# Decay exponents from a broadcast row and a per-partition bias on ScalarE instead of a TensorE matmul, in a Mamba-style mixer

### What is the reference?

```python
dt = jax.nn.softplus(dt + dt_bias)
A = -jnp.exp(A_log)
def step(h, ins):
    x_t, B_t, C_t, dt_t = ins
    dA = jnp.exp(A * dt_t)[..., None, None]
    h = dA * h + B_t[..., :, None] * x_t[..., None, :]
    y_t = jnp.einsum('bhnp,bhn->bhp', h, C_t) + D_param[None, :, None] * x_t
    return (h, y_t)
y = _rms(y, inner_norm_w)
y = y * jax.nn.silu(z)
out = y @ out_proj_w.T
return x + out * RES_MULT
```

### Which lines change?

The exponent is no longer made by a matmul. ScalarE computes relu(cum[s] - cum[t]) for each head in one instruction, from a row of cum broadcast to all partitions (a new 256 KB load in each slot) and a bias in each partition, a column of cum. For this, `decays` stores cum in another layout and also transposed (`cum_t`: 128 tokens on partitions, 16 tiles, 48 heads, by 16 transposes on TensorE), in 12 stores; the high and low parts of cum and the tables are gone. In the mixer, VectorE computes the gate's low part `g_lo` behind the taps and z instead of ahead of them; the output weights' low halves are made in slot 1 instead of slot 2, and in slot 2 TensorE applies them at the end of the slot instead of before the chunk's y.

```diff
@@ decays, sync
-            sp.wait_ge(hi_ready, 1)
-            sp.dma_start(d["cum"][0], cum_hi[:, :].bitcast(F32)).then_inc(stored, 16)
-            sp.wait_ge(lo_ready, 1)
-            sp.dma_start(d["cum"][1], cum_lo[:, :].bitcast(F32)).then_inc(stored, 16)
+            sp.wait_ge(cum_ready, 1)
+            for g in range(GROUPS):
+                sp.dma_start(d["cum"][g].rearrange("t (h c) -> h t c", h=GH),
+                             cum[g * GH:(g + 1) * GH, :].rearrange("h (t c) -> h t c", c=P)).then_inc(stored, 16)
             sp.wait_ge(exp_ready, 1)
             for g in range(GROUPS):
                 sp.dma_start(d["ecum"][g].rearrange("t (h c) -> h t c", h=GH),
                              soft[g * GH:(g + 1) * GH, :].rearrange("h (t c) -> h t c", c=P)).then_inc(stored, 16)
-            sp.wait_ge(stored, 16 * (2 + GROUPS))
+            sp.wait_ge(turned_copied, 2)
+            for g in range(GROUPS):
+                sp.dma_start(d["cum_t"][g], cum_t[:, :, g * GH:(g + 1) * GH]).then_inc(stored, 16)
+            sp.wait_ge(stored, 16 * 3 * GROUPS)
@@ decays, tensor and scalar
+                if b == 1:
+                    pe.wait_ge(cum_ready, 1)
+                    for i in range(2):
+                        for t in range(TILES // 2):
+                            at = (i * TILES // 2 + t) * P
+                            last = pe.transpose(p_ct[i][:, t, :], cum[:, at:at + P], k["ident"][0:HEADS, 0:HEADS])
+                        last.then_inc(turned, 1)
-                    act.activation(cum_hi[:, :], cum[:, :], ACT.Identity).then_inc(hi_ready, 1)
+                if b == 1:
+                    for i in range(2):
+                        act.wait_ge(turned, i + 1)
+                        act.activation(cum_t[:, i * TILES // 2:(i + 1) * TILES // 2, :], p_ct[i][:, :, :], ACT.Identity
+                                       ).then_inc(turned_copied, 1)
@@ decays, vector
-            dve.wait_ge(hi_ready, 1)
-            dve.tensor_tensor(cum_lo[:, :], cum[:, :], cum_hi[:, :], ALU.subtract).then_inc(lo_ready, 1)
@@ mixer, sync
-            def load_rows(g, s):
-
-                wait(sp, d_done, 16, g, s)
...
+            def load_cum(g, s):
+
+                of = d["cum"][g + s // SLOTS, s % SLOTS].partition_broadcast(P)
+                wait(sp, relu_done, 16, g, s)
+                sp.dma_start(cum_row[:, :, :].rearrange("p h c -> p (h c)"), of).then_inc(cum_in, 16)
+
+            def load_cum_columns(g, half_of):
+
+                at = slice(half_of * SLOTS // 2, (half_of + 1) * SLOTS // 2)
+                of = d["cum_t"][g, :, at, :]
+                wait(sp, relu_done, 16, g, (half_of - 1) * SLOTS // 2)
+                sp.dma_start(cum_col[:, at, :], of).then_inc(col_in[half_of], 16)
...
                 if -1 <= s and exists(g, s + 2):
-                    load_rows(g, s + 2)
+                    load_cum(g, s + 2)
+                if s == 1:
+                    load_cum_columns(g, 1)
+                if s == 9 and exists(g, SLOTS):
+                    load_cum_columns(g + 1, 0)
                 if 0 <= s and exists(g, s + 1):
                     load_e(g, s + 1)
@@ mixer, tensor
             def body(g, s):
-                if exists(g, s + 1):
-                    wait(pe, relu_done, 16, g, s + 1)
-                    wait(pe, rows_in, 48, g, 3 * (s + 2), 16)
-                    pe.matmul(p_d[:, :, :], k["cols"][:, :], k["rows"][:, :].rearrange("r (h t) -> r h t", h=GH),
-                              start=True, stop=True).then_inc(d_done, 1)
...
                     if s == 2:
                         wait(pe, w_hi_done, 6, g, 6)
-                        last = split_products(p_o[:, :], (y_hi, w_hi, rounded), (y_lo, w_hi, rest),
-                                              (y_hi, w_lo, (w_lo_done, 6, g, 6)))
+                        split_products(p_o[:, :], (y_hi, w_hi, rounded), (y_lo, w_hi, rest), more=True)
...
+                if s == 2:
+                    split_products(p_o[:, :], (y_hi, w_lo, (w_lo_done, 6, g, 6)), begun=True).then_inc(o_done, 1)
@@ mixer, scalar
                 if exists(g, s + 1):
-                    wait(act, d_done, 16, g, s + 2)
+                    at = (s + 1) % SLOTS
+                    wait(act, cum_in, 16, g, s + 2, 16)
+                    wait(act, col_in[at * 2 // SLOTS], 1, g, (s + 1) // SLOTS + 1, 16)
                     wait(act, y_mm, 16, g, s)
-                    act.activation(m_t[:, (s + 1) % 2, :, :], p_d[:, :, :], ACT.Relu, scale=-1.0).then_inc(relu_done, 1)
+                    for h in range(GH):
+                        ins = act.activation(m_t[:, (s + 1) % 2, h, :], cum_row[:, h, :], ACT.Relu, scale=-1.0,
+                                             bias=cum_col[:, at, h:h + 1])
+                    ins.then_inc(relu_done, 1)
@@ mixer, vector
-                if exists(g, s - 1):
-                    wait(dve, ghi_done, 16, g, s)
-                    wait(dve, o_done, 16, g, s - 3)
-                    dve.tensor_tensor(g_lo[:, (s - 1) % 2, :, :], gate[:, :, :], g_hi[:, (s - 1) % 2, :, :],
-                                      ALU.subtract).then_inc(glo_done, 1)
-
-                if s == 2:
-                    for n in range(2):
-                        weight_lo(g, n)
-
...
+                if exists(g, s - 1):
+                    wait(dve, ghi_done, 16, g, s)
+                    wait(dve, o_done, 16, g, s - 3)
+                    dve.tensor_tensor(g_lo[:, (s - 1) % 2, :, :], gate[:, :, :], g_hi[:, (s - 1) % 2, :, :],
+                                      ALU.subtract).then_inc(glo_done, 1)
...
-                if exists(g, s - 2):
...
+                if exists(g, s - 2) and s != 2:
+                    add_output(g, s)
+                if s == 1:
+                    weight_lo(g, 0)
...
+                if s == 1:
+                    weight_lo(g, 1)
+                if s == 2:
+                    add_output(g, s)
```

More of the change, by code:

```diff
@@ L305, in decays @@
         cum = sb("cum", [HEADS, TOKENS])
-        cum_hi = sb("cum_hi", [HEADS, TOKENS], F32R)
-        cum_lo = sb("cum_lo", [HEADS, TOKENS], F32R)
+        cum_t = sb("cum_t", [P, TILES, HEADS])
         tri = sb("tri", [P, P])
@@ L313, in decays @@
         sum3, s3, inv3, den = (sb(n, [P, 3]) for n in ("sum3", "s3", "inv3", "den"))
-        rows_f = soft[0:10, 0:GH * P]
-        cols_f = soft[0:10, GH * P:GH * P + P]
         p_proj = [ctx.enter_context(nc.psum_tensor(f"p_bcd{i}", [P, SEQ], F32)) for i in range(2)]
@@ L320, in decays @@
         p_mean = ctx.enter_context(nc.psum_tensor("p_mean", [P, 512], F32))
+        p_ct = [ctx.enter_context(nc.psum_tensor(f"p_ct{i}", [P, TILES // 2, HEADS], F32)) for i in range(2)]
         loaded, biases = sem("bd_loaded"), sem("bd_biases")
@@ L325, in decays @@
         cb_done, cb_masked, bt_done, bt_copied = sem("bd_cb"), sem("bd_cbm"), sem("bd_bt"), sem("bd_btc")
-        cum_ready, hi_ready, lo_ready, stored = sem("bd_cum"), sem("bd_hi"), sem("bd_lo"), sem("bd_stored")
-        exp_ready, zeroed = sem("bd_exp"), sem("bd_zeroed")
+        cum_ready, stored = sem("bd_cum"), sem("bd_stored")
+        exp_ready, turned, turned_copied = sem("bd_exp"), sem("bd_turned"), sem("bd_turnedc")
         keep_in = sem("bd_keep")
@@ L336, in _ @@
             for to, of in ((ones, d["ones"]), (tri[:, :], d["tri"]),
-                           (rows_f, d["rows"]), (cols_f, d["cols"]),
                            (k["d_chan"][:, :], d["D"])):
@@ L350, in _ @@
                              soft[g * GH:(g + 1) * GH, :].rearrange("h (t c) -> h t c", c=P)).then_inc(stored, 16)
-            sp.wait_ge(stored, 16 * (2 + GROUPS))
+            sp.wait_ge(turned_copied, 2)
+            for g in range(GROUPS):
+                sp.dma_start(d["cum_t"][g], cum_t[:, :, g * GH:(g + 1) * GH]).then_inc(stored, 16)
+            sp.wait_ge(stored, 16 * 3 * GROUPS)
         @block.gpsimd
         def _(pool):
-            pool.memset(k["rows"][:, :].bitcast(F32), 0.0).then_inc(zeroed, 1)
-            pool.memset(k["cols"][:, :].bitcast(F32), 0.0).then_inc(zeroed, 1)
             pool.memset(k["y_acc"][:, :], 0.0)
@@ L412, in _ @@
             act.wait_ge(evicted_a, BATCH)
-            act.wait_ge(consts, 3)
             act.activation(soft[:, :], dt_pre[:, :], ACT.Abs).then_inc(steps_a, 1)
@@ L430, in _ @@
                                ).then_inc(bt_copied, 1)
+                if b == 1:
[3 more added lines that the diff above has]
+                                       ).then_inc(turned_copied, 1)
         @block.vector
         def _(dve):
-            dve.wait_ge(loaded, 5 * 16)
+            dve.wait_ge(loaded, 3 * 16)
             dve.tensor_copy(k["ident_b"][:, :], k["ident"][:, :]).then_inc(consts, 1)
-            dve.wait_ge(zeroed, 2)
-            dve.tensor_copy(k["rows"][0:10, :], rows_f).then_inc(consts, 1)
-            dve.tensor_copy(k["cols"][0:10, :], cols_f).then_inc(consts, 1)
```

(42 more changed lines are left out.)

### Where does the old version spend its time?

One profiled execution on the slowest core, in us unless ns is written; L12 is line 12 of the kernel. 1 busy time (PEld: TensorE's weight loads), 2 busy tenths in 40 slices (PEclk: granted clock), 3 DMA queues, 4 the chain that ended last, 5 costly groups with the idle time before them and its releaser, 6 DMA issues. The chain is left out here.

```text
span 1699.9 us, 33969 instructions
## 1 busy us (share of the span) xinstructions
PE 1507.9 (89%) x8882; PEld 1089.5 (64%) x8882; DVE 1380.3 (81%) x2956; ACT 1042.7 (61%) x2312; POOL 427.6 (25%) x441
## 2 busy tenths in 40 slices
PE   4467999999999999999999999999999997189998
PEld 1256777777767777677776777767777775044443
DVE  5844888888888888888888888888888885888886
ACT  3633666666666666576665766656656563178786
POOL 4330221222212222122221222212222121054452
PEclk9989999999999999999999999999999998599999
DMA  9612222221222222222222221222212212600000
GB/s 295 216 39 75 65 76 72 72 86 60 73 70 73 86 60 76 75 66 85 60 78 73 67 84 60 79 73 64 86 60 74 78 49 79 253 7 19 19 25 32
DMA packets 74936, 133.50 MB, mean 79 GB/s; under 512 B 11780, under 2 KB 23694, under 8 KB 72920
## 3 DMA queue, kind: packets, MB, share of 16 engines
q1 hardware_dynamic: 73512, 127.93, 23.4%
q0 software_dynamic: 1280, 4.20, 0.9%
HBM read 116.22 MB, written 15.86 MB: 78 GB/s over the span
## 5 line engine op out<-in xcount | busy, mean ns | idle before, releaser
L714 PE MATMUL p_proj<-x_hi,wi_hi 128*128 128x512 f32 x768 | 218.1, 406 | 23.6 <-DVE conv L970 13.5
L966 DVE SCALAR_TENSOR_TENSOR conv<-p_proj,half,conv 128x511 f32<-128x511 f32 (+2 forms) x288 | 214.9, 746 | 7.5 <-ACT conv L858 0.7
L714 PE MATMUL p_proj<-x_lo,wi_hi 128*128 128x512 f32 x768 | 211.8, 398 | 0.0
L714 PE MATMUL p_proj<-x_hi,wi_lo 128*128 128x512 f32 x768 | 211.0, 396 | 0.0
L1039 POOL TENSOR_TENSOR y_acc<-y_acc,sq 128x256 f32<-128x256 f32 x192 | 179.3, 934 | 101.6 <-ACT sq L843 94.1
L943 DVE TENSOR_TENSOR g_lo<-gate,g_hi 128x256 fp32r<-128x256 f32 x192 | 81.7, 426 | 145.8 <-ACT g_hi L840 145.8
L714 PEld LDWEIGHTS p_proj<-x_hi,wi_hi 128*128 128x128 f32 x768 | 139.7, 190 | 75.3 <-DVE conv L970 34.3
L873 ACT ACTIVATE th_x<-conv 128x512 f32<-128x512 f32 x96 | 60.7, 632 | 206.2 <-DVE conv L970 206.1
L1056 POOL TENSOR_TENSOR h_dec<-h_next,e_row 128x256 f32<-128x256 f32 x96 | 69.8, 727 | 404.7 <-DVE h_next L1018 404.7
L1056 POOL TENSOR_TENSOR h_dec<-h_first,e_row 128x256 f32<-128x256 f32 x48 | 31.8, 662 | 543.9 <-DVE c_dec L1011 543.9
L824 ACT ACTIVATE m_t<-p_d 128x512 f32<-128x512 f32 x192 | 114.0, 594 | 88.3 <-PE p_d L722 66.8
(11 more groups left out here) (187 smaller groups left out, 3184.7 us busy)
## 6 DMA issues: line engine op xcount, KB each, us to landing
e_row<-ecum_scratch SPq DMA_DIRECT2D x192, 256.0 KB, 3.3
w_raw<-in_w_ffn SPq DMA_DIRECT2D x12, 1024.0 KB, 8.1
stage<-in_w_in SPq DMA_DIRECT2D x48, 256.0 KB, 3.5
stage<-in_w_ffn SPq DMA_DIRECT2D x48, 256.0 KB, 3.6
cols<-cum_scratch SPq DMA_DIRECT2D x384, 2.0 KB
stage<-in_w_out SPq DMA_DIRECT2D x24, 256.0 KB, 2.8
tern_scratch<-piece SPq DMA_DIRECT2D x48, 128.0 KB, 1.8
tern<-tern_scratch SPq DMA_DIRECT2D x12, 512.0 KB, 5.8
```

The costliest lines, as they stand in the source:

```text
L714: last = pe.matmul(out, w[c], x[c], start=(p == 0 and c == 0), stop=(p == len(passes) - 1 and c == len(w) - 1))
L966: dve.scalar_tensor_tensor(out=cv[:, back:], in0=p_proj[j % 2][:, 0:SEQ - back], scalar=half[:, 6 * j + tap:6 * j + tap + 1], in1=cv[:, ba ...
```

### How fast was the old version?

| | before |
|---|---|
| median of 3 runs | 1697.71 us (1693.85 to 1702.05) |
| profiled execution | 1701.68 us, span 1699.9 us |
| TensorE matmul (PE) busy | 1507.9 us, 89% |
| VectorE (DVE) busy | 1380.3 us, 81% |
| ScalarE (ACT) busy | 1042.7 us, 61% |
| GpSimd (POOL) busy | 427.6 us, 25% |
| DMA | 133.50 MB, 79 GB/s, queue 1 busy 23.4% |

### Did it help?

Slower: a run takes 1.5% more time than it did.

The changed kernel takes 1722.96 us (median; 1720.52 to 1730.11) where the kernel before took 1698.12 us beside it: ratio 1.0154, 95% interval 1.0114 to 1.0193. It is slower by 24.8 us. The forecast was 1690 us, 8 us less than before, with a range up to 1742; the time lies inside the range, but the change went the other way.

What follows compares the result with a forecast made beforehand. The prediction took TensorE to bound the mixer, with the stores' price in the decays stage: 1698 - 84 (mixer) + 76 (stores) = 1690 us, range 1645 to 1742; faster 0.46, within half a per cent 0.19, slower 0.35.

Steps and rivals of the forecast that it cites:

- 84 us less in the mixer: Mixer: p_d removed, less waiting for the output weights' low halves, VectorE's g_hi wait filled; about -84 us.
- 76 us more for the stores: End of the decays stage: 12 new cum_t stores of 16-byte pieces come wholly behind the others; 76 us, half or double possible.
- 53 ns a piece: Decays stage stores: piece cost if today's 64 pieces use only four engines; 6.8 us a store, 81 us for twelve.
- 62 us of its 84 to the removed matmul: Mixer, TensorE: without p_d, 0.23 to 0.42 us a slot come free over 192 slots; 44 to 80 us, say 62.
- clean slots: Mixer slots where TensorE waits for nothing: matmuls back to back, 6.08 us from one p_d to the next.
- ScalarE's room: Mixer: ScalarE was said to have room for four Relus of 128 columns in place of one.
- at most 0.75 us more a slot: Mixer, ScalarE: added time of four Relus instead of one, from x_dec's narrow ones at 0.334 us each at most.
- priced at 22 us: Mixer: output weights' low halves, ready a slot sooner and used last, free most of TensorE's 27.6 us wait, say 22.
- VectorE's 145.8 us wait for g_hi: Mixer: VectorE no longer meets this wait with nothing else to do, keeping projection banks draining on time; no separate size.
- Little waiting: Mixer: 256 KB more loaded each slot, ahead of e_row on the same queue, was expected to cause little waiting.

### Why was the prediction wrong?

The kernel became 24.8 us slower because twelve new stores move the transposed running sums in 24,576 pieces of 16 bytes, and the stage ends only when they have landed. From the first of them to the start of the next stage pass 93.6 us; with the same bytes in pieces of 256 bytes 8.2 us pass and the kernel takes 1640.8 us instead of 1723.0. With only these stores added to the kernel before it takes 1798.1 us instead of 1697.4. Both directions of the test agree.

The prediction added two terms, 84 us less in the mixer and 76 us more for the stores. The profiled executions have 72.5 us less (65.1 in the slots, 7.4 behind them) and 87.4 us more (the next stage starts 90.7 us later, less 3.3 us that lie in earlier, unchanged work). Either size put right by itself would have given 1701 or 1702 us, about no change; both are needed for the sign. With the 3.3 us they make 18 us; the other 6 are the spread of single executions, for the medians differ by 24.8 us and the profiled executions by 18.8.

Point by point:

- **The stores were seen and priced too low.** The prediction took 53 ns a piece from the pacing of stores with 512-byte pieces, supposing that these use four of the 16 transfer engines (no run shows how many they use), got 81 us, and then rounded down to 76 because short pieces carry little data. The trace has 61 ns a piece on each engine (15,867 pieces in 60 us) and 87 us for the twelve. A short piece was no cheaper for carrying less. The Trainium skill, page "DMA: Bandwidth & Descriptors", section "Why small descriptors are slow (HBM only)", puts the penalty down to about three cycles a packet and 32 bytes of descriptor data; the trace agrees that pieces and not bytes cost (93.6 against 8.2 us for the same bytes), but no run here shows whether those two make up the 61 ns. The Trainium skill, same page, section "Specifications", asks for at least 512 bytes a transfer for full rate. That alone did not decide: 256-byte pieces went out at 0.56 us a store (6.66 us for twelve), no slower than the 512-byte ones at 0.68 us (8.19 us for twelve), and both may be limited by the issuing.

- **The mixer's total was nearly right, for the wrong reasons; that was luck.** The forecast gave 62 us of its 84 to the removed matmul. Measured on top of the new order, moving the exponents from TensorE to ScalarE is worth nothing: with the order alone 1638.3 us, with the order and the new exponents (and stores in pieces of 256 bytes) 1640.8; the first to the last slot take 1205.0 and 1205.3 us. Without the new order, also with pieces of 256 bytes, the new exponents make the kernel slower, 1733.7 us against 1697.4.

- **The step that failed there: TensorE's clean slots were taken for all slots.** The clean slots did get shorter, by 0.25 us (6.08 to 5.83 us), about one pass. But in one group, from projection to projection, against the new order alone, nine of the 16 slots are 0.2 to 0.3 us shorter, 2.2 us together, and six are 0.1 to 0.5 us longer, 2.2 us together. In two of the six VectorE makes the taps and also the next group's low halves, and it sets the pace: from one mask product to the next, with no pause between, it takes 6.96 and then 6.37 us with the matmul and without it. In a third, at the group's boundary, TensorE waits 1.5 us for x_dec from ScalarE instead of 0.8. With the order alone TensorE is busy 98% of the mixer's middle and VectorE 90%; with the matmul gone as well TensorE is at 96% and VectorE still at 90%. Part of what TensorE no longer does it waits: 19.6 us for the taps instead of 6.7, and 17.6 us for x_dec instead of 4.9.

- **ScalarE's room was read from a busy share.** It had 61% busy, and the estimate of at most 0.75 us more a slot was fair (244.3 us for the four Relus against 114.0 for one, 0.68 us a slot). But ScalarE and VectorE wait for each other: ScalarE for the taps, VectorE for g_hi. Idle time in such a ring is latency, not room. In the old order part of the added 0.68 us went round it, TensorE's wait for the taps rose from 13.5 to 51.1 us, and the mixer from 1266 to 1302 us, 0.19 us a slot. TensorE's clock has a share in this, an estimated 5 to 10 us: it was at its lower level for about 61 us of that mixer and 24 us of the one before. The extra load may have one too, which no run parts from the Relus.

- **The new order was the whole gain and was priced at 22 us.** Moving g_lo behind the taps alone brings 56 us: VectorE's 145.8 us wait for g_hi shrinks to 48.6, and the taps no longer stand behind it. The prediction named this wait and gave it no number. The output weights' low halves alone bring 19 us, near the forecast 22, though part of it is TensorE's clock, which no longer falls behind the wait for them; with g_lo moved already they bring 3 to 5 us more, and that wait was by then down from 27.6 to 13.8 us.

- **The extra 256 KB a slot cost little that shows, but it was not tested alone.** "Little waiting" was expected. VectorE's wait for e_row is 25.9 us with it against 17.6 with the order alone, and ScalarE waits 17.9 us for the new row. Where VectorE sets the pace its 8 us would count, so the exponents on ScalarE without such a load might have gained that much.

Not settled: why the same stores took 8.6 us more on the kernel before, and whether a piece of 16 bytes costs more than one of 64 would.

### What carries over to other kernels?

Count the pieces of a transfer before its bytes: here 24,576 pieces of 16 bytes, 0.4 MB, cost as much as 14 slots of the main loop. Laying them out on chip first (16 small ScalarE copies in place of two) gave nearly all of it back: the stage was then 2 us longer than in the kernel before (33.6 us against 31.5 from one of its loads to the next stage) instead of 87. When an instruction is moved off a busy engine, ask what the engine that takes it over is waiting for: if two engines wait for each other each slot, added time can go round their ring, however idle they look. And a wait that stands ahead of work that does not need it is worth a run of its own: moving one instruction brought 56 us here, and taking 192 matmuls off TensorE nothing.

### What did the runs show of the hardware?

- A store of 16-byte pieces from SBUF to DRAM ran at 61 ns a piece and engine in the changed kernel (64 with the stores alone), 4 GB/s over all 16 engines, with the profile's DMA share at 1.73, above 1 (packet times overlap).

- After the 87 us in which TensorE did nothing, the mixer's first 10 us ran at a granted clock of 0.55, near the lower of the two levels (1.2 GHz), against 0.83 in the kernel before, whose TensorE had worked until the stage's end; 10 us later it was 1.00 in both. The long idle time is not all of it: with 256-byte pieces, where TensorE had also worked nearly until the stage's end, the first 10 us had 0.66. The windows of the kernel after:

```profile
240.00:250.00 10.00, 5.43 (x15) 4.30 (x16) 2.93 (x11) 2.21 (x4) 0.00 (x0) 0.55 0.48 147
250.00:260.00 10.00, 8.39 (x38) 6.37 (x37) 7.74 (x13) 5.51 (x12) 0.00 (x0) 1.00 0.13 27
```

- Within the mixer the granted clock fell to 0.50 for a while after TensorE had waited, as for the output weights' low halves (2.4 to 2.6 us): about 24 us in all in the kernel before, 61 us with the new exponents in the old order, and none, after the mixer's start, with the new order alone. In such a stretch four matmuls of p_y took 0.65 us instead of 0.39, and the slot took 0.9 us or more longer. A wait of TensorE cost more here than its length.

- VectorE's mask product (`m_t<-m_t,cb`) takes 693 ns in the kernel before and 808 ns with the new order (807 with g_lo moved alone), and GpSimd's `h_dec<-h_next,e_row` 727 and 1041 ns. In the kernel after, one such product took 1.16 us instead of 0.69. The Trainium skill, page "SBUF — State Buffer", section "SBUF: two separate sides", says that a VectorE instruction with two SBUF inputs and a GpSimd instruction that reads SBUF exclude each other for their whole length; the longer means agree with the two now meeting more often, but no run here parted them.
